# Second pass over the adjacency matrix: pieces of 128 full rows in place of 256 half rows

## The edit

A piece is now 128 rows of all 5120 columns, its quarters 1280 columns wide; the size of a slot stays. A `tt` buffer (256 rows, ten sets of columns) is filled by two turns, one from each piece of the block. So both pieces of a block are in use from its first buffer to its last. Set numbers in `xS` and `Zm` follow the new order of columns.

```diff
 ROWS2 = 256
-RB = ROWS2 // BLK
 NG2 = N // ROWS2
 PIECES = 2
-QW = N // PIECES // Q
+PROWS = ROWS2 // PIECES
+RB = PROWS // BLK
+QW = N // Q
 SETS = N // P
-SETS_P = SETS // PIECES
 SLOTS = 4
 TJ = 10
-TPP = SETS_P // TJ
+TPG = SETS // TJ
...
         def quarter(n, q):
 
-            m, c = n // PIECES, n % PIECES
-            rows = adj[m * ROWS2:(m + 1) * ROWS2, (c * Q + q) * QW:(c * Q + q + 1) * QW]
+            rows = adj[n * PROWS:(n + 1) * PROWS, q * QW:(q + 1) * QW]
             return rows.rearrange("(b r) c -> r b c", r=BLK)
...
         def wait_slot(eng, n):
 
             if n >= SLOTS:
-                eng.wait_ge(tt_made, TPP * (n - SLOTS + 1))
+                m, c = divmod(n - SLOTS, PIECES)
+                eng.wait_ge(tt_made, PIECES * TPG * m + PIECES * (TPG - 1) + c + 1)
...
             while b < G * Q:
-                c, rest = divmod(g * G * Q + b, Q * SETS_P)
-                q, j = divmod(rest, SETS_P)
-                end = min(G * Q, b + SETS_P - j)
-                runs.append((b, end, c * SETS_P + j, q))
+                q, j = divmod(g * G * Q + b, SETS)
+                end = min(G * Q, b + SETS - j)
+                runs.append((b, end, j, q))
                 b = end
...
-                act.wait_ge(tt_read, 2 * PIECES * TPP * (m + 1))
+                act.wait_ge(tt_read, 2 * TPG * (m + 1))
...
-            for n in range(PIECES * NG2):
+            def piece_in(n):
+
                 slot = n % SLOTS
                 dve.wait_ge(raw2_sp[slot], 32 * (n // SLOTS + 1))
                 dve.wait_ge(raw2_act[slot], 32 * (n // SLOTS + 1))
-                if n == 0:
-                    dve.wait_ge(p2_done, 2 * NG * NB)
-                for h in range(TPP):
-                    v = n * TPP + h
+
+            dve.wait_ge(p2_done, 2 * NG * NB)
+            for m in range(NG2):
+                for h in range(TPG):
+                    v = m * TPG + h
                     if v >= TBUF:
                         dve.wait_ge(tt_read, 2 * (v - TBUF + 1))
-                    blocks = raw2[:, slot, :, h * TJ * BLK:(h + 1) * TJ * BLK].rearrange("p b (j c) -> p j b c", c=BLK)
-                    dve.transpose(tt[:, v % TBUF, :, :].rearrange("p j (b r) -> p j b r", r=BLK), blocks).then_inc(tt_made, 1)
+                    for c in range(PIECES):
+                        n = m * PIECES + c
+                        if h == 0:
+                            piece_in(n)
+                        blocks = raw2[:, n % SLOTS, :, h * TJ * BLK:(h + 1) * TJ * BLK].rearrange("p b (j c) -> p j b c", c=BLK)
+                        rows = slice(c * PROWS, (c + 1) * PROWS)
+                        dve.transpose(tt[:, v % TBUF, :, rows].rearrange("p j (b r) -> p j b r", r=BLK), blocks).then_inc(tt_made, 1)
...
-                for t in range(PIECES * TPP):
-                    v = m * PIECES * TPP + t
-                    pe.wait_ge(tt_made, v + 1)
+                for t in range(TPG):
+                    v = m * TPG + t
+                    pe.wait_ge(tt_made, PIECES * (v + 1))
```

## The program it belongs to

```python
# layer 0 (cut)
h = adj @ (adj.T @ e)
out = layernorm(h) * ln_gamma + ln_beta + x
x = _layernorm(x + out)
# layer 1, with X = x and Wt = adj
h = jnp.tanh(jnp.concatenate([X, tcol], axis=1) @ W1 + b1)
u_intra = h @ W2 + b2
XB = X @ B.T
u_comm = Wt @ XB - jnp.sum(Wt, axis=1, keepdims=True) * XB
return _layernorm(x + u_intra + u_comm)
```

## The kernel as it stood

| | |
|---|---|
| time, median of 3 runs | 977.15 us (965.63 to 977.28) |
| the profiled execution's own time, its span | 967.94 us, 966.1 us |
| busy: PE, DVE, ACT, POOL | 831.3, 402.0, 213.3, 100.0 us |
| DMA: bytes, mean rate over the span | 244.55 MB, 253 GB/s |
| second pass (720 to 930 us): granted TensorE clock | 0.77 to 0.89 of full speed |

### One profiled run, no edit

One profiled execution on the slowest core, in us unless ns is written; L12 is line 12 of the kernel. 1 busy time (PEld: TensorE's weight loads), 2 busy tenths in 40 slices (PEclk: granted clock), 3 DMA queues, 4 the chain that ended last, 5 costly groups with the idle time before them and its releaser, 6 DMA issues.

```text
span 966.1 us, 16608 instructions
## 1 busy us (share of the span) xinstructions
PE 831.3 (86%) x6662; PEld 576.6 (60%) x6662; DVE 402.0 (42%) x357; ACT 213.3 (22%) x382; POOL 100.0 (10%) x182
## 2 busy tenths in 40 slices
PE   5889999999999999999999999987666757666665
PEld 4667677777777677767777677844344434343343
DVE  1232232322132323232322663687565565656554
ACT  1332322332233222333323244110000000000000
POOL 3120000000000000000000452021111111111112
PEclk9999999999999999999999998699988887888897
DMA  8999999898989999999995543999999999999991
GB/s 254 282 266 261 273 271 272 253 282 261 279 251 253 298 249 293 241 283 250 275 255 111 110 94 70 241 331 324 325 320 266 295 298 260 302 282 290 288 290 24
DMA packets 173943, 244.55 MB, mean 253 GB/s; under 512 B 20204, under 2 KB 81748, under 8 KB 173908
## 3 DMA queue, kind: packets, MB, share of 16 engines
q1 hardware_dynamic: 119152, 175.84, 66.5%
q10 hardware_dynamic: 54756, 68.22, 26.5%
HBM read 242.72 MB, written 1.31 MB: 253 GB/s over the span
## 4 chain that ended last, share of the span: by engine, by line
PE 61%; DMA 23%; SPq 9%; DVE 3%; issue 2%; ACT 1%; POOL 1%; ACTq 0%; POOLq 0%; DVEq 0%
DMA raw<-in_adj_dram 22%; PE ps L803 18%; PE ps L774 17%; PE ps L759 13%; SPq L238 6%; PE ps L935 3%; DVE tt L716 2%; PE ps L785 2%; PE ps L904 2%; SPq L332 1%; DMA rawq<-in_adj_dram 1%; PE ps L867 1%; PE ps L880 1%; SPq L318 1%; PE ps L872 1%
## 5 line engine op out<-in xcount | busy, mean ns | idle before, releaser
L935 PE MATMUL ps<-tt,Zm 128*64 128x256 f32 x1600 | 222.8, 438 | 109.2 <-DVE tt L716 108.3
L716 DVE STREAM_TRANSPOSE tt<-raw 128x2560 f32<-128x2560 f32 x80 | 222.6, 2823 | 132.9 <-DMA raw<-in_adj_dram 117.1
L935 PEld LDWEIGHTS ps<-tt,Zm 128*64 128x64 f32 x1600 | 135.0, 158 | 190.6 <-issue 101.7
L600 DVE TENSOR_TENSOR hT<-hT,ps 128x512 f32<-128x512 f32 x100 | 68.8, 688 | 337.4 <-PE ps L803 337.4
L392 ACT COPY AT<-ps 128x1024 f32<-128x1024 f32 x140 | 134.8, 1015 | 286.7 <-PE ps L803 286.3
L774 PE MATMUL ps<-raw,E 128*64 128x256 f32 x1600 | 190.8, 383 | 0.0
L774 PEld LDWEIGHTS ps<-raw,E 128*64 128x64 f32 x1600 | 114.1, 138 | 58.1 <-issue 2.6
L759 PE MATMUL ps<-ident,raw 128*128 128x128 f32 x1120 | 139.0, 278 | 0.0
L759 PEld LDWEIGHTS ps<-ident,raw 128*128 128x128 f32 x1120 | 122.3, 142 | 24.7 <-issue 24.2
L803 PE MATMUL ps<-AT,y 128*64 128x256 f32 x1120 | 136.3, 385 | 0.0
L803 PEld LDWEIGHTS ps<-AT,y 128*64 128x64 f32 x1120 | 74.3, 136 | 41.6 <-issue 10.5
(11 more groups left out here) (82 smaller groups left out, 370.4 us busy)
## 6 DMA issues: line engine op xcount, KB each, us to landing
raw<-in_adj_dram SPq DMA_DIRECT2D x100, 1024.0 KB, 9.3
raw<-in_adj_dram SPq DMA_DIRECT2D x80, 640.0 KB, 25.8
raw<-in_adj_dram ACTq DMA_DIRECT2D x80, 640.0 KB, 16.0
rawq<-in_adj_dram ACTq DMA_DIRECT2D x120, 128.0 KB, 6.1
rawq<-in_adj_dram SPq DMA_DIRECT2D x120, 128.0 KB, 7.6
out_dram<-X SPq DMA_DIRECT2D x20, 64.0 KB, 26.1
X<-in_x_dram SPq DMA_DIRECT2D x1, 512.0 KB, 9.7
X<-in_x_dram SPq DMA_DIRECT2D x1, 384.0 KB, 11.1
```

Of the source, the lines that this page charges most:

```text
L600: dve.tensor_tensor(cols, cols, ps[:, BANK_P2 + g % 2, :], ALU.add).then_inc(h_added, 1)
L716: dve.transpose(tt[:, v % TBUF, :, :].rearrange("p j (b r) -> p j b r", r=BLK), blocks).then_inc(tt_made, 1)
L935: ins = pe.matmul(acc(m)[half:half + D, :], Zm[:, k, :], tt[:, v % TBUF, i, :], start=(k < 2), stop=(k >= SETS - 2))
```

## On the chip

The edit cost 3.0% of the run time.

| | before | after |
|---|---|---|
| time, median | 977.21 us (965.63 to 979.65, 4 runs) | 1012.55 us (1001.05 to 1036.78, 4 runs) |
| ratio | | 1.030, 95% interval 1.015 to 1.045 |
| span of the profiled execution | 966.1 us | 1005.3 us |

The changed kernel scatters more than the one before; the ratio leaves out its runs that lie over 1.5% above its fastest, here 1018 and 1037 us.

What follows compares the result with a forecast made beforehand. The prediction took the DMA engines' loads to bound the second pass. Fewer, longer packets would save 20 us and 13 us would be given back, about 7 us gained: 966 us, range 946 to 988.

Steps and rivals of the forecast that it cites:

- The loads set the pace of the second pass: Second pass: DMA engines set the pace, at a full share and 286 GB/s, against 223 us busy each for VectorE and TensorE.
- VectorE's shorter turns: Second pass: turns of 1280 elements take about 1.49 us each, 12 us more VectorE time in all, off the path.
- A packet has 18 ns fixed: Second-pass load packets: near 18 ns fixed, so 5120 bytes take about 250 ns in place of 268; about 20 us gained.
- 13 us given back: Second pass: up to 7 us as slots come free in pairs, 6 us for eight turns after the last landing, not two.
- The way to the other side: Second-pass loads: time per byte doesn't fall, queues empty 1 us in each of 20 blocks; about 1010 us; slower by over 2%: 0.10.

## Looking back

### Why the prediction was wrong

**The main cause.** The change doubled the load packets from 2560 to 5120 bytes, and the two queues together then filled the on-chip memory at 285 GB/s in place of 342 (265 in place of 286 beside stores). The same 96 MB took 363.9 us in place of 323.5 us, which is the loss; some 30 of these 40 us, by an estimate, come from the lower rate while both queues load, the rest from a longer time in which one of them is alone. With only the reads of the change in the kernel before it took 1021.46 us, against 972.1 us for the kernel before beside it; with short packets put back into the changed kernel, 984.14 us (965 to 995). A long packet is not slow in itself: with the same packets from the same rows spread over all 128 partitions, in a kernel that then sums other products, the rate was 416 GB/s and the time 882.85 us.

**What the loads wait for.** Each DMA of a load, a quarter of a piece, goes to 32 partitions. One queue alone moved 198 to 207 GB/s there with packets of 2560 to 10240 bytes, and two queues dealt out so that both fill partitions 0 to 63 (then 64 to 127) moved 208. The Trainium skill, SBUF — State Buffer, section "Door 1: The DMA port swizzle", says that partitions 0 to 31 reach eight of the 16 ports into SBUF, that 32 to 63 reach the same eight, and that eight ports give about 218 GB/s at most. By that rule, the 200 and the 208 agree. The Trainium skill, SBUF — State Buffer, section "Can I just issue two DMAs to hit both halves?", states that two DMAs at once, one for each half, gave only 6% more than one. Here the trace differs: two queues gave 71% more with 2560-byte packets (342 over 200) and 19% with 10240 (247 over 207); the measurement decides.

**Why length matters.** In the changed kernel, from 951 to 954 us, a store on q1, SyncE's queue, runs beside loads on q10, ScalarE's (packets, MB, share):

```profile
DMA packets 246, 0.63 MB, mean 211 GB/s; under 512 B 128, under 2 KB 128, under 8 KB 246
...
q1 hardware_dynamic: 123, 0.07, 12.6%
q10 hardware_dynamic: 123, 0.57, 89.2%
```

Each queue moved 123 packets, large or small, as if the queues took turns by packets and not by bytes. The Trainium skill, DMA: Bandwidth & Descriptors, section "Queues, rings and completion order", says that an engine takes turns between its queues in whole packets, each of typically 9 to 17 descriptors. By that rule, the equal counts agree; they don't show how many of the profile's packets make one turn. While q1's are small, nearly all bytes go to one half of the partitions, and the rate is 211 GB/s, that of one queue alone. With two load queues an engine is on one half for a whole packet; the longer that is, the more engines may be on the same half at once. That last step fits the four rates (342, 302, 285, 247 GB/s at 2560, 4096, 5120 and 10240 bytes) but is argued: no run shows which engine writes where.

**The steps, one by one.**
- The loads set the pace of the second pass: right.
- VectorE's shorter turns, 1.49 us each, 12 us more in all, off the path: right in the size of one (1.479 us); in all its busy time grew by 4.6 us. They weren't quite off the path: with slots released in pairs the turns make up 6% of the chain that ended last, before 2%. But the DMA engines were not short of work for it, their share stayed full.
- A packet has 18 ns fixed, so one of 5120 bytes takes 250 ns, and 20 us are gained: this step failed. It compared 134 ns for 2560 bytes with 39 ns for other packets of about 460 bytes and put the difference down to a fixed part. All packets of q10, loads and others, then took 274 ns on average beside stores (780 to 930 us). The time of a packet was set by what else went to its half of the partitions. The trace of the kernel before had the hint: 200 GB/s at a full DMA share with one queue, 342 with two.
- 13 us given back, 7 at the start as slots come free in pairs and 6 at the end for eight turns in place of two: wrong as well, near nothing at both. From 620 us to the last landing both kernels still had 96 MB to load. And after the last landing four turns followed before, not two, without a gap between them, and seven in the changed kernel, not eight. From the first of them to the end it took 22.6 us before and 21.4 us after. The timeline of the kernel before, and after it that of the changed one:

```profile
943.53 11.02 DVE L716 STREAM_TRANSPOSE tt<-raw 128x2560 f32<-128x2560 f32 x4 [5.87 <-DMA raw<-in_adj_dram]
```
```profile
983.94 9.87 DVE L723 STREAM_TRANSPOSE tt<-raw 128x1280 f32<-128x1280 f32 x7 [3.47 <-DMA raw<-in_adj_dram]
```

- The way to the other side, about 1010 us, named a time that came near, with the wrong mechanism for most of it: it let time per byte stay and the queues run empty for 1 us in each of 20 blocks. The DMA share stayed at 1.02 and time per byte rose. That the number came near was luck.

### What to carry to other kernels

Before making DMA packets longer, look at how many partitions the loads in flight fill, and compare the GB/s of a stretch with one queue against one with two: a full DMA share doesn't show a crowded destination. Where a layout forces loads into 32 partitions, let the queues fill opposite halves and keep packets short; loads that each cover all 128 partitions were worth far more here (416 GB/s against 342) than any length of packet, though a kernel that turns such a layout rightly was not built.

### What was not expected of the hardware

The time of a packet depended on its destination and its neighbours more than on itself: a 5120-byte packet was part of 203, 285 and 416 GB/s in three settings. The Trainium skill, DMA: Bandwidth & Descriptors, section "Specifications", states an HBM limit of about 358 GB/s for one core. The 416 GB/s lie above it, in a run of one core; the measurement decides. And while loads were slower, the granted TensorE clock of 780 to 930 us fell too, from 0.85 to 0.74, with TensorE busy in 84 us of them in place of 97; it was not what set the time, as TensorE waited 149.0 us for VectorE and VectorE 137.6 us for loads.
